# Shared first statistics, separate stages for the first loads, and urgency terms in a planned schedule

**Profiler page.** One profiled execution on the slowest core, in us unless ns is written; L12 is line 12 of the kernel. 1 busy time (PEld: TensorE's weight loads), 2 busy tenths in 40 slices (PEclk: granted clock), 3 DMA queues, 4 the chain that ended last, 5 costly groups with the idle time before them and its releaser, 6 DMA issues.

```text
span 685.0 us, 15692 instructions; the slowest of 8 cores (675.7 to 685.0 us)
## 1 busy us (share of the span) xinstructions
PE 530.6 (77%) x5864; PEld 280.8 (41%) x5864; DVE 466.2 (68%) x1255; ACT 420.2 (61%) x595; POOL 184.6 (27%) x429
## 2 busy tenths in 40 slices
PE   0336877898689998887898878889887559986767
PEld 0123333344235444343344534333344324446657
DVE  6727887888668879868868758896852578913422
ACT  0213566586668798565779558756876426774554
POOL 0242220506404526314502714241042400200000
PEclk9855899999989999998989889996999858996798
DMA  7386202010331302300231112300000320000000
GB/s 155 95 204 179 84 15 62 2 33 1 90 83 33 87 3 75 101 33 2 86 87 33 44 45 75 87 1 32 2 3 0 89 68 24 4 2 0 1 5 4
DMA packets 33087, 34.70 MB, mean 51 GB/s; under 512 B 8125, under 2 KB 27366, under 8 KB 32598
## 3 DMA queue, kind: packets, MB, share of 16 engines
q1 hardware_dynamic: 33014, 33.71, 18.6%
HBM read 23.20 MB, written 10.29 MB: 49 GB/s over the span
## 4 chain that ended last, share of the span: by engine, by line
PE 50%; DVE 16%; ACT 10%; issue 8%; DMA 7%; POOL 5%; SPq 3%; ACTq 0%; DVEq 0%; POOLq 0%
PE bank_pv L1316 13%; PE dve_bank L1179 9%; PE act_pair L1267 6%; DVE top L1211 6%; ACT probs L1291 5%; PE act_pair L1087 4%; PE dve_bank L1082 4%; PE act_pair L1451 3%; PE dve_bank L1457 2%; DMA k_scratch<-split_k 2%; DMA q_stack<-neg_top 2%; PE dve_bank L1186 2%; DMA k_first<-k_scratch 1%; ACT work L1490 1%; ACT inner L1109 1%
## 5 line engine op out<-in xcount | busy, mean ns | idle before, releaser
L1211 DVE TENSOR_REDUCE top<-dve_bank 128x1 f32<-128x512 f32 (+2 forms) x496 | 293.0, 633 | 73.2 <-PE dve_bank L1186 41.5
L1291 ACT ACTIVATE probs<-act_pair,powers 128x1024 f32<-128x1024 f32 (+2 forms) x288 | 267.7, 971 | 78.7 <-PE act_pair L1267 58.4
L1316 PE MATMUL bank_pv<-probs,values 128*9 128x256 f32 (+2 forms) x2304 | 153.2, 363 | 3.1 <-POOL probs L1297 1.8
L1297 POOL TENSOR_SCALAR_AFFINE_SELECT probs<-probs 128x512 f32<-128x512 f32 x96 | 60.5, 639 | 220.5 <-ACT probs L1291 220.4
L1179 PE MATMUL dve_bank<-k_first,q_stack 56*128 56x512 f16 (+3 forms) x416 | 76.4, 380 | 32.4 <-DVE top L1211 19.1
L1267 PE MATMUL act_pair<-q_stack,k_first 58*128 58x256 f16 (+3 forms) x704 | 73.2, 287 | 18.1 <-DMA q_stack<-neg_top 12.8
L1316 PEld LDWEIGHTS bank_pv<-probs,values 128*9 128x9 f32 x2304 | 46.4, 90 | 53.6 <-issue 26.9
L1179 PEld LDWEIGHTS dve_bank<-k_first,q_stack 56*128 56x128 f16 x416 | 21.3, 96 | 84.7 <-DVE top L1211 44.6
L1267 PEld LDWEIGHTS act_pair<-q_stack,k_first 58*128 58x128 f16 x704 | 26.5, 97 | 54.3 <-DMA q_stack<-neg_top 16.9
L1087 PE MATMUL act_pair<-d_t,w 128*128 128x256 f32 (+2 forms) x88 | 36.9, 526 | 3.4 <-ACT d_t L1099 2.7
L1082 PE MATMUL dve_bank<-w,inner 128*128 128x128 f32 x208 | 27.7, 291 | 13.9 <-ACT inner L1109 12.1
(11 more groups left out here) (156 smaller groups left out, 755.9 us busy)
## 6 DMA issues: line engine op xcount, KB each, us to landing
we<-in_we SPq DMA_DIRECT2D x9, 512.0 KB, 4.2
q_scratch<-split_q SPq DMA_DIRECT2D x11, 256.0 KB, 2.9
q_stack<-q_scratch SPq DMA_DIRECT2D x12, 224.0 KB
k_scratch<-split_k SPq DMA_DIRECT2D x8, 256.0 KB, 3.1
w<-in_wd SPq DMA_DIRECT2D x8, 256.0 KB, 4.3
k_scratch<-split_k SPq DMA_DIRECT2D x16, 128.0 KB, 2.0
q_stack<-q_scratch SPq DMA_DIRECT2D x4, 448.0 KB
k_first<-k_scratch SPq DMA_DIRECT2D x6, 256.0 KB
```

Source lines behind the costliest of these rows:

```text
L1211: nc.vector.reduce_max(dst[:, half * HM + heads[0]:half * HM + heads[0] + len(heads), qt], bank_of("max", q, i)[:, 0:len(heads) * n].rearr ...
L1291: nc.scalar.activation(dst, src, ACT.Exp, scale=powers[:, layer_of(k) % 2, 4:5]).then_inc(act_took, 1)
L1297: nc.gpsimd.affine_select(out=tile, in_=tile, compare_op=ALU.is_ge, fill=0.0, base=0, pattern=[[0, G], [1, P]], channel_multiplier=-1).the ...
L1316: last = nc.tensor.matmul(bank_pv[q % len(bank_pv)][32 * g:32 * g + V_COLS, first + lo:first + hi], values[:, par, x, s * G + g, :], probs ...
```

**Timings so far.**

| what | value |
|---|---|
| time, median of 3 runs | 689.04 us |
| profiled execution, its own time | 686.69 us |
| span of its slowest core | 685.0 us (all cores 675.7 to 685.0) |
| TensorE busy | 530.6 us, 77% |
| VectorE busy | 466.2 us, 68% |
| ScalarE busy | 420.2 us, 61% |
| GpSimd busy | 184.6 us, 27% |
| mean granted TensorE clock, by core | 0.884 to 0.892 |
| share of the chain that ended last | PE 50%, DVE 16%, ACT 10%, issue 8%, DMA 7%, POOL 5%, SPq 3% |

**Reference program.**

```python
def _ln(x, w, b):
    m = x.mean(-1, keepdims=True)
    v = ((x - m) ** 2).mean(-1, keepdims=True)
    return (x - m) * jax.lax.rsqrt(v + 1e-06) * w + b

h = _layernorm(x)                        # eps 1e-5, no weights
for l in range(4):
    xn = _ln(h, ln1_w[l], ln1_b[l])
    q, k, v = heads(xn @ Wq.T + bq), heads(xn @ Wk.T + bk), heads(xn @ Wv.T + bv)   # 16 heads of 8
    scores = (q @ k.T + _rel_shift((q + u) @ _pos_emb(S).T)) * 8 ** -0.5
    p = softmax(where(causal, scores, NEG))
    h = h + (p @ v) @ Wo.T + bo
    fn = _ln(h, ln2_w[l], ln2_b[l])
    h = h + gelu(fn @ W1[l].T + b1[l]) @ W2[l].T + b2[l]
x = x + h
return x + SCALE * (shared(_layernorm(x)) + sum over the top 2 of 8 experts, weighted by the gates)
```

**Change tried.** The first block's statistics are taken once. From the one variance two roots are worked out side by side, one for `h` itself and one for the first layer's norm (`var * (1 + EPS_LAYER) + EPS_OUT * EPS_LAYER`), with one set of Newton steps on twice the columns. `a_centred` is centred from the raw `h`, and the centring of `h` in place becomes a stage of its own, `x_centre`, behind it. In the planner the first loads are split in two stages, `first` and `table`; the blocks 1 and 2 and the first max depend on the second. The order of the DMA issues themselves is the same within these two functions. `SLACK` of TensorE goes from 200 to 300 and that of ScalarE from 300 to 200. The choice among stages goes by `tail` plus a term in ns by engine and kind of stage (`SOONER`), and the modelled cost of a table load is charged to the end of a stage and not to its start. The diff, cut to its core:

```diff
@@ -211,8 +211,15 @@
 ACT_PAIRS, DVE_BANKS = 2, 3
 BANKS_OF = {"act": ACT_PAIRS, "dve": DVE_BANKS}
 TO_READER, TO_ARRAY, TO_OTHER, NEW_SHAPE, NEW_TABLE = 260, 160, 70, 95, 1283
-LANDING = {"shift": 2000, "store": 3300, "load": 4000}
-SLACK = {"pe": 200, "act": 300, "dve": 300, "pool": 300, "sp": 300}
+LANDING = {"first": 900, "shift": 2000, "store": 3300, "load": 4000}
+SLACK = {"pe": 300, "act": 200, "dve": 300, "pool": 300, "sp": 300}
+SOONER = {("pe", "max"): 3681, ("pe", "context"): -3403, ("pe", "d"): 3405, ("act", "score"): -6013,
+          ("act", "copy"): -3078, ("act", "d"): 14095, ("act", "gelu"): -6749, ("dve", "a"): 5491,
+          ("dve", "d"): 2737, ("dve", "top"): 1057, ("pe", "top"): -291, ("dve", "context"): -734,
+          ("pe", "a"): 449, ("act", "high"): 796}
 class Stage:
@@ -274,10 +281,14 @@
     def full(name, ns, bank, *after):
         add("pe", name, ns, *after, bank=bank, shape="full")
-    add("sp", ("first",), 8000)
+    add("sp", ("first",), 3300)
+    add("sp", ("table",), 9300, ("sp", ("first",)))
     for b, (t0, n) in enumerate(BLOCKS):
-        add("dve", ("x", b), n * 720 + 2000, ("sp", ("first",)), b and ("dve", ("x", b - 1)),
-            b and ("dve", ("a", 0, "centre")))
+        if b == 0:
+            add("dve", ("x", b), n * 410 + 2500, ("sp", ("first",)))
+            add("dve", ("x_centre",), n * 310, ("dve", ("a", 0, "centre")))
+        else:
+            add("dve", ("x", b), n * 720 + 2000, ("sp", ("table",)), ("dve", ("x", 1) if b == 2 else ("x_centre",)))
     for name in (("rot",), ("shift", 0), ("wd", 0), ("late",), ("wa", 1), ("wd", 1)):
         add("sp", name, 300, ("sp", ("load", 0, 1)))
     for l in range(2, L):
@@ -303,17 +314,18 @@
     in_turn = k and ("pe", ("a", before, "v"))
     selected = own and ("dve", ("a", k, "select"))
-    add("dve", ("a", k, "stats"), n * 410 + 360 + 1500 * a_short(k),
-        ("dve", ("d", k - NB, "down") if k >= NB else ("x", 2 if k else 0)),
-        k and (a_centred_by(before), ("a", before, "centre")))
+    if k:
+        add("dve", ("a", k, "stats"), n * 410 + 360 + 1500 * a_short(k),
+            ("dve", ("d", k - NB, "down") if k >= NB else ("x", 2)), (a_centred_by(before), ("a", before, "centre")))
     if k % NB == 0:
-        add("dve", ("a", k, "squares"), 1300, k and ("dve", ("a", k - NB, "scale")), l and ("sp", ("wa", l)))
+        add("dve", ("a", k, "squares"), 1300, k and ("dve", ("a", k - NB, "scale")),
+            ("sp", ("wa", l) if l else ("first",)))
         full(("a", k, "scale"), 100, "dve", ("dve", ("a", k, "squares")), in_turn)
         add("dve", ("a", k, "scale"), 1800)
     if not a_short(k):
         add("pool", ("a", k, "newton"), NEWTON * 4 * 280, ("dve", ("a", k, "stats")))
     add(a_centred_by(k), ("a", k, "centre"), n * (400 if a_centred_by(k) == "dve" else 800),
-        ("dve", ("a", k, "stats")) if a_short(k) else ("pool", ("a", k, "newton")),
+        ("dve", ("x", 0) if k == 0 else ("a", k, "stats")) if a_short(k) else ("pool", ("a", k, "newton")),
         k and ("pe", ("a", before, "turn")))
     full(("a", k, "turn"), n * 224, "act", (a_centred_by(k), ("a", k, "centre")), in_turn)
     add("act", ("a", k, "turn"), 350 + 0.84 * width, before >= REGULAR and ("dve", ("a", before, "select")))
@@ -361,7 +373,7 @@
         if not half:
             diag = k < REGULAR and k0 + columns == (tiles_of(k)[qt] + 1) * P
             add("pe", ("max", q, i), in_rows(len(heads) * columns) + 10 + diag * (10 + in_rows(P * len(heads))),
-                i == 0 and ("sp", load_of(k, s)), last and ("pe", (*last[:2], last[2] - 1 if last[2] % 2 else last[2])),
+                i == 0 and ("sp", load_of(k, s)), q == i == 0 and ("sp", ("table",)), last and ("pe", (*last[:2], last[2] - 1 if last[2] % 2 else last[2])),
                 bank="dve", shape="rows")
         masked, merges = k >= REGULAR and k0 == HALF * slot_of(k), two_chunks(k) and i == len(items) - 1
         add("dve", ("max", q, i), 105 + 1.04 * columns * len(heads) + 170 * masked + 260 * merges, last and ("dve", last),
...
@@ -497,9 +510,10 @@
                 at = max(at, reader.end + TO_ARRAY)
         if engine == "pe" and shape != stage.shape:
             at += NEW_SHAPE
-        if stage.table and table != stage.table:
-            at += NEW_TABLE
         return at
+    def urgency(stage):
+        return stage.tail + SOONER.get((stage.engine, stage.name[0]), 0)
     filled = set()
     for _ in every:
@@ -509,12 +523,12 @@
             starts = [(at, x) for at, x in starts if at is not None]
             if starts:
                 soon = min(at for at, _ in starts) + SLACK[engine]
-                at, stage = max(((at, x) for at, x in starts if at <= soon), key=lambda c: (c[1].tail, -c[0]))
+                at, stage = max(((at, x) for at, x in starts if at <= soon), key=lambda c: (urgency(c[1]), -c[0]))
                 if choice is None or at < choice[0]:
                     choice = at, stage
         at, stage = choice
         engine = stage.engine
-        stage.end = free[engine] = at + stage.ns
+        stage.end = free[engine] = at + stage.ns + NEW_TABLE * (stage.table not in (None, table))
         orders[engine].append(stage.name)
         waiting[engine].remove(stage)
         shape = stage.shape if engine == "pe" else shape
...
@@ -750,11 +764,15 @@
                 dve.wait_ge(chain, at + 2)
                 nc.vector.scalar_tensor_tensor(r, w, 1.5, r, ALU.add, ALU.mult).then_inc(chain, 1)
-        def centre(ops, dst, src, moments, root, i):
-            return ops.tensor_scalar(dst, src, moments[:, i, 0:1], root[:, 1, i:i + 1], ALU.subtract, ALU.mult)
-        LN_X = sum(ln_ops(n, True) + n for _, n in BLOCKS)
+        def centre(ops, dst, src, moments, root, i, mean=None):
+            mean = i if mean is None else mean
+            return ops.tensor_scalar(dst, src, moments[:, mean, 0:1], root[:, 1, i:i + 1], ALU.subtract, ALU.mult)
+        LN_FIRST = 2 * BLOCKS[0][1] + 3 + 3 * NEWTON
+        LN_X = LN_FIRST + BLOCKS[0][1] + sum(ln_ops(n, True) + n for _, n in BLOCKS[1:])
         def bank_of(*use):
@@ -793,6 +811,12 @@
         def a_centre(eng, ops, k):
             tiles = block_tiles(k)
+            if k == 0:
+                eng.wait_ge(ln_x, LN_FIRST)
+                for i in range(len(tiles)):
+                    last = centre(ops, a_centred[:, i, :], h[:, i, :], a_moments, a_root, len(tiles) + i, i)
+                last.then_inc(a_normed, 1)
+                return
             eng.wait_ge(ln_a, A_LN[k] + ln_ops(len(tiles), a_short(k)))
             if k > 0:
...
@@ -1539,16 +1565,16 @@
         def first_loads(sp):
             xv = x_d.rearrange("(t p) c -> p t c", p=P)
-            def load_x(b):
-                t0, n = BLOCKS[b]
-                sp.dma_start(h[:, t0:t0 + n, :], xv[:, t0:t0 + n, :]).then_inc(x_in[b], 16)
-            load_x(0)
+            sp.dma_start(h[:, 0:BLOCKS[0][1], :], xv[:, 0:BLOCKS[0][1], :]).then_inc(x_in[0], 16)
             load_a_weights(sp, 0)
             sp.dma_start(ident[:, :], ident_d).then_inc(ident_in, 16)
             sp.dma_start(rot[:, :, 0:BANK], rot_d[:, :, 0:BANK]).then_inc(rot_in, 16)
-            load_x(1)
-            load_x(2)
+        def load_tables(sp):
+            xv = x_d.rearrange("(t p) c -> p t c", p=P)
+            for b in range(1, NB):
+                t0, n = BLOCKS[b]
+                sp.dma_start(h[:, t0:t0 + n, :], xv[:, t0:t0 + n, :]).then_inc(x_in[b], 16)
             for dst, src in ((shift_ident[:, :], shiftid_d), (ident64[:, :, :], ident64_d), (mask_b[:, :, :], maskb_d)):
                 sp.dma_start(dst, src).then_inc(mask_in, 16)
@@ -1574,11 +1600,39 @@
         def load_expert(sp, e):
             sp.dma_start(we[:, e, :], we_d[e]).then_inc(we_in, 16)
+        def first_statistics(dve):
+            n = BLOCKS[0][1]
+            var, root = a_moments[:, 0:n, 1], a_root
+            for i in range(n):
+                nc.vector.bn_stats(a_stat[:, i, :], h[:, i, :]).then_inc(ln_x, 1)
+            dve.wait_ge(ln_x, n)
+            for i in range(n):
+                nc.vector.bn_aggr(a_moments[:, i, :], a_stat[:, i, :]).then_inc(ln_x, 1)
+            dve.wait_ge(ln_x, 2 * n)
+            nc.vector.tensor_scalar(root[:, 0, 0:n], var, EPS_OUT, None, ALU.add).then_inc(ln_x, 1)
+            nc.vector.tensor_scalar(root[:, 0, n:2 * n], var, 1 + EPS_LAYER, EPS_OUT * EPS_LAYER, ALU.mult, ALU.add)\
+              .then_inc(ln_x, 1)
+            dve.wait_ge(ln_x, 2 * n + 2)
+            nc.vector.tensor_scalar(root[:, 1, 0:2 * n].bitcast(I32), root[:, 0, 0:2 * n].bitcast(I32), -0.5,
+                                    float(0x5f3759df), ALU.mult, ALU.add).then_inc(ln_x, 1)
+            short_newton_steps(dve, ln_x, 1 - 2 * n, 2 * n, root)
+        def first_centre(dve):
+            n = BLOCKS[0][1]
+            dve.wait_ge(ln_x, LN_FIRST)
+            for i in range(n):
```

(15 more changed lines are left out.)

**Predicted.** The prediction took the start to be bound by a chain on VectorE. From 689.0 us it took 5.5 for the start and 4 for the reorder, giving 679.5 us, between 667 and 692.

**Effect.** The kernel now needs 8.2% less time.

The kernel with the change takes 634.73 us (median, 631.2 to 636.24), against 690.92 us for the kernel before in the same comparison. The ratio is 0.9184, with a 95% interval of 0.9146 to 0.9221, so the change takes off 8.2%. Forecast were 679.5 us and at best 667. Executions in which one die ran at a lower clock, such as one of the four of the kernel before (715.59 us), are in the medians and in no ratio, and for the kernel with gelu alone held back, where two of four are such (701.51 and 711.69 us), the other two are given.

What follows compares the result with a forecast made beforehand.

Steps and rivals of the forecast that it cites:

- The first statistics: Kernel start, VectorE: second statistics of `h` (3.50 us) and its centring (1.11 us) leave the path, 4.6 us.
- The rest of the start: Rotations at the start: "a" sooner on VectorE gives 1 to 3 us, against a table wait; 1 us net.
- What an earlier start gains should largely pass through: Between 90 and 500 us, TensorE busy 353.22 of 410 us: the start's about 5.5 us should largely pass through.
- A freer choice of tables can add little: ScalarE's ten gelu table loads at 1283 ns: nearly each gelu has its own already, so little gain.
- The urgency terms: TensorE's 57 us idle time and the end: ScalarE's "d" 14 us sooner, exponentials 6 us later; reorder gains 4 us.
- The other side: Exponentials held back leave TensorE waiting, a quarter more idle time, 14 us: 697.5 us; slower by over 1% 0.16.

Runs made afterwards that it cites:

- the kernel with gelu alone held back: Kernel after, with only the gelu table load charged to the start of the stage again: 686.0 and 691.44 us.
- the new start alone: Kernel after with the planner's rules of before (no urgency terms, old slacks, table load charged to the start): 684.68 us, ratio 0.9944.

**Why the prediction was wrong.**

The main cause of the 8.2% is where the planner charges the load of ScalarE's function table that gelu needs. Charged to the start of a stage, it made gelu look 1283 ns later than the exponentials that were ready, and the planner picks only among stages that can start within 200 or 300 ns (the slack) of the earliest; so in the kernel before, gelu stood behind exponentials in all of the first six steps (a step is one block of tokens in one layer). Charged to the end, with everything else of the change in place, gelu starts 1.3 to 3.6 us after the last `up` (the product that feeds it) in the same six steps. Putting that charge back alone turns 634.7 us into 694.1, and putting it back for gelu alone gives 686.0 and 691.4; in the kernel before, moving the charge alone gives 666.7 us from 689.6. By itself it is thus worth 3.2 of the 8.2 points, and with it taken back the other parts together gain nothing.

- **The first statistics.** The prediction had the centred first block, `a_centred`, done at about 13.7 us instead of 18.14, by 3.50 us of statistics and 1.11 us of centring taken off. It was done at 12.59. From the start of the statistics to the end of the centring it took 9.25 us before and takes 4.71 after, so the second pass went as forecast. The further microsecond is that the statistics begin at 7.88 us, before at 8.89: the short operations on the weights' scale factors (`powers`), which stood ahead of them from 7.68 to 8.98 us, now stand behind, though the operations on the weights ahead of both began 1.0 us later in the profiled execution of after (6.86 against 5.84).
- **The rest of the start.** The prediction counted 1 us net for the rotations, and with the first statistics 5.5 us. The first exponential came 11.1 us earlier (55.02 against 66.08). The first rotation started 7.8 us sooner, and the rotation of the second block waited 0.91 us for its table where it had waited 6.78; what each of these gave was not run apart. Up to the first exponential this term of the sum was sized too small.
- **"What an earlier start gains should largely pass through."** This failed. With the new start alone the first exponential came at 54.14 us, 12 us sooner, but the first gelu at 151.67 against 149.31, and the kernel gained 0.56%, some 4 us. The busy shares of the stretch from 90 to 500 us (TensorE 353 of 410 us) had been read as a sign that an earlier start would pass through. They do not show that the next layer waited for a gelu that stood in a queue.
- **"A freer choice of tables can add little."** This is the step that made the prediction wrong, and with it the 4 us that it gave the whole reorder: the moved charge alone is worth 3.2% (689.6 to 666.7 us). The prediction counted loads, 10 for gelu at 1283 ns, and asked how many could be saved. The loads rose from 24 to 28 and the kernel became 56 us shorter. What mattered was the place of gelu: in the first six steps it stood 8.9 to 22.0 us behind the last `up`, with 6 to 14 exponentials between, and now stands 1.3 to 3.6 us behind. ScalarE's timeline before had this in plain view (`up` ended at 140.37 us, gelu began at 149.31), and the chain of waits ran from that gelu over the next layer's norm, projection, store and load to the first max matmul at 196.95. The prediction did not ask which stages the planner's rule on the earliest start shuts out. The Trainium skill ("ScalarE: Activation LUTs", "Table sets: the hidden batching unit") advises batching activations by table set; by that rule the old order, with fewer loads, would be the better one. The measurement decides against it here, as the work behind gelu is on the longest way and one load is 1.28 us.
- **The urgency terms.** The prediction took them for the whole of the reorder, 4 us, and expected ScalarE's "d" stages sooner and exponentials later to bring the feed-forward stages forward. That direction was right, the size was not. On top of the moved charge the terms are worth 2.8 points (654.0 to 634.7 us), of which the five of ScalarE give 2.0. Without the moved charge no gain is seen: 694.1 us with them, 684.7 without (these two differ in the slacks as well). So the sum of single parts says little: the new start is worth 0.6% alone, and with the moved charge already there the new start and slacks give 2.1 points (from 0.9676 to 0.9463 of the time before).
- **The other side.** That exponentials held back would starve TensorE (697.5 us) did not happen. TensorE was busy 361 of the 410 us after where it was 353, at a granted clock of 0.98 where it was 0.93.

The prediction looked for the reorder's gain in TensorE's idle time between 90 and 500 us, 57 us. Idle time in a fixed window is no budget: after, there are still 49 us of it, but the window holds more work (4204 matmuls against 4074). By landmarks on core 7, whose span fell by 56.2 us, 25.7 us came before the first gelu (11.1 of them before the first exponential), 23.7 between it and the eighth, and 6.8 from there to the end.

Left open: what the slacks (TensorE 300, ScalarE 200) give by themselves was not run apart; they are in the 2.1 points with the start. That the terms work by shortening ScalarE's way from a step's first "d" stage (the output projection) to its gelu was not isolated: summed over the first seven steps it is 185.5 us without terms, 173.3 without ScalarE's and 157.2 with all, but it is also 185.5 us in the kernel before with the charge moved, which is 13 us slower than the one without terms. A part of the gain is clock: on core 7 the same 5864 matmuls took 517.7 us after and 530.6 before, at a mean granted clock of 0.924 and 0.885. No run separates that from the shorter waits, so how much of the 56 us is clock stays open.

**What to carry to other kernels.**

When a scheduler picks among the stages that can start soon, ask which stages its readiness rule can never pick. Here a switching cost did harm in a filter ahead of the priority, and none in the time that the chosen stage takes. In the trace, look at each rare stage on a shared engine (gelu here): how long was its input ready, what ran in between, and does the chain of waits go through it? Here four extra switches at 1.28 us each were cheap beside a late start of the longest way.

Work taken off the start was worth only what the next queue let through (11 to 12 us at the first exponential, 4 us at the end). Test it together with what it feeds, since parts of a schedule don't add.

**What the hardware showed that was not expected.**

- A switch of ScalarE's table cost its load and no more: `up` ended at 122.26 us, the load began at 122.28 and took 1.28, and gelu began at 123.57. From the end of that activation to the start of gelu, with another table, it was 1.31 us. The Trainium skill ("ScalarE: Activation LUTs", "What ACT_TABLE_LOAD costs") states about 1283 ns for the load, with which the trace agrees, and a drain of about 1380 ns more for each switch, which does not show here.
- The granted clock of TensorE, between its levels of 1.2 and 2.4 GHz, was higher in the denser schedule; which of the two follows from the other no run here shows. In the stretch from 60 to 480 us on core 7 the granted clock was 0.91 before and 0.98 after, TensorE being busy 357 and 374 of the 420 us.
